# Eight-core Flamingo block: the first FFN's second products run three units behind its up products, up weights travel two units ahead, and the attention head is reordered

## The chip, the cores and the metric

The program runs on the eight cores of one Trainium2 chip. Each core computes one of the eight batch elements with its own copy of all weights; the cores exchange nothing. The time is device microseconds from start to end on the slowest core. It is given as the median of several runs.

## The reference, cut to what matters

```python
# per core: x is 128 x 256, ctx is 128 x 256
x = x + tanh(g_xattn[0]) * softmax_attention(layernorm(x), ctx, mask)      # one head, keys = values = ctx
x = x + tanh(g_ffn[0])   * moe0(layernorm(x))   # 8 experts, 256 -> 1024 -> 256, gelu, top 2, biases b1 and b2
x = x + tanh(g_xattn[1]) * sigmoid_attention(layernorm(x), ctx)
x = x + tanh(g_ffn[1])   * moe1(layernorm(x))   # 64 experts, 256 -> 176 -> 256, silu, top 6, and a shared gated one
```

Every expert is computed for every token, and a combine weight, zero for the experts not chosen, scales it. All of it is float32.

## The kernel before, in words

The experts' hidden columns are cut into 38 units of 512: units 0 to 15 are the first FFN (two units per expert), units 16 to 37 the second. Each unit has an up product (`up(v)`, 16 passes of 128x128 on TensorE in float32, L297) and a second product (`down0(v)` or `down1(v)`). The second product is made from two roundings: ScalarE writes the upper part of the unit's second weights (`upper_weights`, L482), VectorE the remainder (`lower_weights`, L608), and the hidden activations are split in the same way (`split_hidden0`, L626 and L618). In the first FFN `down0` is 12 matmuls (L323 to L325).

**Transfers.** All weights arrive through one queue that SyncE (SP) fills, in this order: x, the up weights of unit 0 (`w_first`, 512 KB), then pairs of 1024 KB, then near the middle a small gate matrix, the shared expert's up weights (768 KB) and second weights (384 KB, `sh_down`), then pairs to the end, and `w_last`. Pair v holds the second weights of unit v and the up weights of unit v + 1. Twelve pair slots exist in SBUF. `load_pair(v)` waits until a slot's up weights have been multiplied and its second weights have been split.

**First FFN.** TensorE's order is written by hand: up(0), gate, up(1), then for v from 2 to 15 up(v) and down0(v - 2), then down0(14) and down0(15). ScalarE's order in its iteration v is gelu(v), then `upper_weights` for the units of `split_in(v)`: unit v up to iteration 7, one further unit there, and after that unit v + 1. VectorE does `split_hidden0(v)`, `lower_weights` of the same units, and on even v from 4 on it adds an expert's result to x (`add_expert`, L669), the last two behind the loop with `lower_shared` (L613) between them.

**Behind the first FFN.** ScalarE's order is `upper_shared` (L487, waits for `sh_down`), a table load, `upper_weights(16)` (waits for pair 16), and only then the right half of the normalized x, `xn` (L552), and the sigmoids of the scores (L555). VectorE's order is add_expert(6), `lower_shared`, add_expert(7), statistics (L602, L603), `x_low`, the left half of `xn` (L759), `lower_weights(16)` (L608), and then the sums of the scores (L763), for which the second attention waits.

**Head.** Before the first FFN stands the first attention, a chain of short operations that goes back and forth between the engines: mean (L373), centred x (L696), scores (L383), row maximum (L702, L703), `rstd` and `score_scale` on GpSimd (L242, L254), `ctx_c` (L528) and `probs` (L531) on ScalarE, row sum, its inverse and the row's gain (L713 to L715), their spread over all partitions (L404), `probs_g` (L721), and the read-out (L408, L411). `keep_warm` (L265) multiplies zeros while TensorE has nothing else: 8 before the mean, 1 before the probabilities.

Of the kernel before, what the change touches and what calls it, by code (L numbers as in the profile page):

```python
# [50 lines left out]
WARM_START, WARM_SOFTMAX0, WARM_NORM2 = 8, 1, 2  # L51
# [35 lines left out]
def flamingo_kernel(nc, pack, b2, w_first, w_pairs, w_last, w_sh_up, w_sh_down, out):  # L87
    with ExitStack() as stack:
# [41 lines left out]

        masked = sb("masked", [P, S + 1])
# [10 lines left out]
        row_gain = sb("row_gain", [P, 1])  # L142
# [36 lines left out]
        first_up_in = sem("first_up_in")  # L179
# [5 lines left out]
        rows_turned, ctx_turned, ctx_rows_ready, gain_ready, gain_spread, probs_g_ready = (  # L185
            sem(n) for n in ("rows_turned", "ctx_turned", "ctx_rows_ready", "gain_ready", "gain_spread", "probs_g_ready"))
# [17 lines left out]
        def up_of(v):  # L204
            return weights_sb[:, (v - 1) % PAIR_SLOTS, 0:UP].rearrange("p (k f) -> p k f", k=KD)
# [7 lines left out]
        def _(sp):  # L213
            def load_pair(v):

                if v >= PAIR_SLOTS - 1:
                    sp.wait_ge(up_done, ups_through(v - PAIR_SLOTS + 1))
                if v >= PAIR_SLOTS:
                    sp.wait_ge(w_lo, v - PAIR_SLOTS + 1)
                if v < UNITS - 1:  # L220
# [4 lines left out]
            sp.dma_start(packed[:, X_T:CTX_T], pack[:, X_T:CTX_T]).then_inc(first_in, 16)
            sp.dma_start(up_of(0).rearrange("p k f -> p (k f)"), w_first).then_inc(first_up_in, 16)
# [35 lines left out]
        def _(pe):  # L262
# [136 lines left out]
            keep_warm(WARM_SOFTMAX0)  # L399
            pe.wait_ge(probs_ready, 1)  # L400
            nc.tensor.transpose(ps_b[:, 0:S], probs[:, 0:S], ident[:]).then_inc(probs_turned, 1)
            pe.wait_ge(gain_ready, 1)
            pe.wait_ge(ctx_low_ready, 1)
            nc.tensor.transpose(ps_m[:, 0:S], row_gain[:].broadcast_to([P, P]), ident[:]).then_inc(gain_spread, 1)  # L404
# [10 lines left out]
            for v in range(2, FIRST1):  # L415
# [8 lines left out]
                down0(v - 2)  # L424
# [52 lines left out]
        def _(act):  # L477
# [406 lines left out]
```

## Time and profile before

| | us |
|---|---|
| median of 3 runs | 150.71 (150.58 to 150.88) |
| the profiled execution, its own time | 150.43 |
| span of the slowest cores in it (0, 5 and 7) | 148.6 |
| spans of the others | 147.9 to 148.4 |
| TensorE busy on the page's core | 143.5 |

The span runs from a core's first to its last instruction; 1.8 us of the execution's own time lie outside it. Times in the rows are microseconds from the start of the core's span. For an operation of the trace the first number is its start, the second its duration (of the whole group where "xN" stands behind it), and in brackets stands the idle time of the engine just before it and what ended it. A float32 matmul of the program appears in the trace as two records.

### The profile page before, as it was taken

The page shows a single profiled execution, that of the slowest core. Times are in us where ns is not written, and L with a number is a line of the kernel's source. Part 1 is how long each engine was busy: PE and PEld are TensorE (multiplying, and loading weights), DVE is VectorE, ACT ScalarE, POOL GpSimd, SP SyncE. Part 2 cuts the span into 40 slices and gives each one's busy share as a digit, 9 for nine tenths or more (in the row PEclk, how much of TensorE's full clock was granted, in tenths as well). Part 3 has the DMA queues.
Part 4 walks back from the last instruction along what each step waited for, and adds up shares of the span by engine and source line. Part 5 has one row for each costly group of instructions (what it writes and reads, how often), then busy time and mean ns, then how long its engine had stood idle before and what let it go on. Part 6 is the DMA issues. An engine that isn't in the chain of part 4 may idle for free.

```text
span 148.6 us, 2934 instructions; the slowest of 8 cores (147.9 to 148.6 us)
## 1 busy us (share of the span) xinstructions
PE 143.0 (96%) x1110; PEld 136.3 (92%) x1110; DVE 111.3 (75%) x197; ACT 92.6 (62%) x169; POOL 5.1 (3%) x15
## 2 busy tenths in 40 slices
PE   7979999999999999979999999999999999999992
PEld 8869999989999999977999999999999999999992
DVE  0447999878898687867689987776777776777762
ACT  3147966656767768387659876556666556666330
POOL 2101400000000000010100000000000000000000
PEclk9999999999999999999999999999999999999999
DMA  3999999999999999999999999999999999300001
GB/s 116 241 289 322 331 342 326 326 333 353 342 324 368 326 327 333 335 346 351 329 342 349 337 337 326 309 340 337 309 329 355 335 331 352 149 0 0 4 0 35
DMA packets 6509, 41.74 MB, mean 281 GB/s; under 512 B 728, under 2 KB 1248, under 8 KB 1760
## 3 DMA queue, kind: packets, MB, share of 16 engines
q1 hardware_dynamic: 6336, 41.36, 83.7%
q10 hardware_dynamic: 160, 0.20, 0.4%
q8 instruction: 9, 0.15, 0.4%
q14 instruction: 4, 0.03, 0.1%
HBM read 41.42 MB, written 0.13 MB: 280 GB/s over the span
## 4 chain that ended last, share of the span: by engine, by line
PE 70%; DMA 19%; SPq 5%; DVE 2%; ACT 1%; issue 1%; DVEq 0%; ACTq 0%
PE ps_up L297 34%; DMA sh_down_sb<-in_w_sh_down 19%; PE ps_o L334 14%; PE ps_o L336 7%; PE ps_up L265 3%; SPq L229 2%; SPq L230 2%; PE ps_up L309 2%; PE ps_o L323 1%; PE ps_o L325 1%; PE ps_o L324 1%; SPq L221 1%; PE ps_up L357 1%; DVE sh_split L613 1%; PE ps_m L453 1%
## 5 line engine op out<-in xcount | busy, mean ns | idle before, releaser
L297 PE MATMUL ps_up<-xt,weights_sb 128*128 128x128 f32 x592 | 71.8, 275 | 0.0
L297 PEld LDWEIGHTS ps_up<-xt,weights_sb 128*128 128x128 f32 x592 | 69.1, 192 | 0.9
L608 DVE TENSOR_TENSOR split<-weights_sb,split 128x1024 fp32r<-128x1024 f32 x38 | 46.3, 1220 | 1.4 <-ACT split L482 1.1
L482 ACT ACTIVATE split<-weights_sb 128x1024 fp32r<-128x1024 f32 x38 | 40.0, 1057 | 3.1 <-DMA weights_sb<-in_w_pairs 3.1
L334 PE MATMUL ps_o<-split,hid_hi 128*128 128x512 f32 x84 | 32.0, 415 | 0.0
L618 DVE TENSOR_TENSOR hid_lo<-hid,hid_hi 128x512 fp32r<-128x512 f32 (+1 forms) x38 | 26.0, 685 | 1.0 <-ACT hid_hi L492 0.5
L515 ACT ACTIVATE act_sb<-ps_up 128x512 f32<-128x512 f32 x21 | 12.5, 596 | 19.3 <-PE ps_up L297 19.3
L504 ACT ACTIVATE hid<-ps_up,packed 128x128 f32<-128x128 f32 x60 | 17.1, 370 | 11.2 <-PE ps_up L297 11.2
L679 DVE TENSOR_TENSOR hid<-act_sb,comb_t 128x512 f32<-128x512 f32 x21 | 14.5, 692 | 12.8 <-ACT act_sb L515 12.8
L336 PE MATMUL ps_o<-split,hid_lo 128*128 128x256 f32 x84 | 23.5, 280 | 0.0
L323 PE MATMUL ps_o<-split,hid_hi 128*128 128x256 f32 x68 | 20.4, 300 | 0.0
L324 PE MATMUL ps_o<-split,hid_hi 128*128 128x256 f32 x68 | 19.2, 283 | 0.0
L325 PE MATMUL ps_o<-split,hid_lo 128*128 128x256 f32 x68 | 19.2, 283 | 0.0
L334 PEld LDWEIGHTS ps_o<-split,hid_hi 128*128 128x128 f32 x84 | 15.8, 189 | 2.9
L336 PEld LDWEIGHTS ps_o<-split,hid_lo 128*128 128x128 f32 x84 | 15.9, 190 | 0.0
L492 ACT ACTIVATE hid_hi<-hid 128x512 fp32r<-128x512 f32 (+1 forms) x22 | 13.6, 616 | 3.0 <-DVE hid L790 1.7
L323 PEld LDWEIGHTS ps_o<-split,hid_hi 128*128 128x128 f32 x68 | 13.0, 191 | 0.5 <-issue 0.3
L324 PEld LDWEIGHTS ps_o<-split,hid_hi 128*128 128x128 f32 x68 | 13.0, 191 | 0.0
L325 PEld LDWEIGHTS ps_o<-split,hid_lo 128*128 128x128 f32 x68 | 13.0, 191 | 0.0
L626 DVE CAST hid_hi<-hid 128x512 fp32r<-128x512 f32 x16 | 6.8, 425 | 5.1 <-ACT hid L504 3.0
L265 PE MATMUL ps_up<-const-float32-0.0 128*128 128x128 f32 x22 | 4.8, 387 | 0.8 <-PEq L876 0.8
L265 PEld LDWEIGHTS ps_up<-const-float32-0.0 128*128 128x128 f32 x22 | 4.3, 292 | 0.7 <-issue 0.7
(152 smaller groups left out, 85.6 us busy)
## 6 DMA issues: line engine op xcount, KB each, us to landing
weights_sb<-in_w_pairs SPq DMA_DIRECT2D x37, 1024.0 KB, 27.8
sh_up_sb<-in_w_sh_up SPq DMA_DIRECT2D x1, 768.0 KB, 29.2
weights_sb<-in_w_first SPq DMA_DIRECT2D x1, 512.0 KB, 6.0
weights_sb<-in_w_last SPq DMA_DIRECT2D x1, 512.0 KB, 23.5
sh_down_sb<-in_w_sh_down SPq DMA_DIRECT2D x1, 384.0 KB, 28.4
packed<-in_pack ACTq DMA_DIRECT2D x1, 190.0 KB, 3.6
packed<-in_pack SPq DMA_DIRECT2D x1, 128.0 KB, 3.4
out_x<-x_rows SPq DMA_DIRECT2D x1, 128.0 KB, 1.7
```

The costliest lines, as they stand in the source:

```text
L297: m = nc.tensor.matmul(dst[:, c * S:(c + 1) * S], up_of(v)[:, k, c * P:(c + 1) * P], (xr_t if v == 0 else xt)[:, k, :], start=k == 0, stop ...
L323: nc.tensor.matmul(dst, hi, weights[:, 0, cols], start=start and c == 0, stop=False)
L324: nc.tensor.matmul(dst, hi, weights[:, 1, cols], start=False, stop=False)
L325: m = nc.tensor.matmul(dst, lo, weights[:, 0, cols], start=False, stop=stop and c == CHUNKS - 1)
L334: nc.tensor.matmul(dst[:].rearrange("p (h d) -> p h d", h=2), hi, weights[:, :, cols], start=start and c == 0, stop=False)
L336: m = nc.tensor.matmul(dst[:, D:2 * D], lo, weights[:, 0, cols], start=False, stop=stop and c == chunks - 1)
L482: nc.scalar.activation(split[:, v % SPLIT_SLOTS, 0, :], down_of(v), ACT.Copy).then_inc(w_hi, 1)
L492: nc.scalar.activation(hid_hi[:, at % HID_SLOTS, 0:chunks, :], hid[:, at % 2, 0:chunks, :], ACT.Copy).then_inc(hid_hi_done, 1)
L504: m = nc.scalar.activation(hid[:, v % 2, c, :], src, ACT.Gelu_apprx_tanh, bias=packed[:, col:col + 1])
L608: nc.vector.tensor_tensor(split[:, slot, 1, :], down_of(v), split[:, slot, 0, :].bitcast(F32), ALU.subtract).then_inc(w_lo, 1)
L618: nc.vector.tensor_tensor(hid_lo[:, slot, 0:chunks, :], hid[:, at % 2, 0:chunks, :], hid_hi[:, slot, 0:chunks, :].bitcast(F32), ALU.subtra ...
L679: nc.vector.tensor_tensor(hid[:, at % 2], act_sb[:, at % 2], comb1_t[:].unsqueeze(1).broadcast_to([P, CHUNKS, S]), ALU.mult).then_inc(scal ...
```

## The change

The diff, cut to its core:

```diff
-WARM_START, WARM_SOFTMAX0, WARM_NORM2 = 8, 1, 2
+WARM_START, WARM_NORM2 = 6, 2
...
         def up_of(v):
-            return weights_sb[:, (v - 1) % PAIR_SLOTS, 0:UP].rearrange("p (k f) -> p k f", k=KD)
+            return weights_sb[:, (v - 2) % PAIR_SLOTS, 0:UP].rearrange("p (k f) -> p k f", k=KD)
...
-                if v >= PAIR_SLOTS - 1:
-                    sp.wait_ge(up_done, ups_through(v - PAIR_SLOTS + 1))
+                if v >= PAIR_SLOTS - 2:
+                    sp.wait_ge(up_done, ups_through(v - PAIR_SLOTS + 2))
...
-            sp.dma_start(up_of(0).rearrange("p k f -> p (k f)"), w_first).then_inc(first_up_in, 16)
+            for v in range(2):
+                sp.dma_start(up_of(v).rearrange("p k f -> p (k f)"), w_first[v]).then_inc(first_up_in[v], 16)
...
-            keep_warm(WARM_SOFTMAX0)
             pe.wait_ge(probs_ready, 1)
...
-            for v in range(2, FIRST1):
+            up(2)
+            for v in range(3, FIRST1):
                 up(v)
...
-                down0(v - 2)
+                down0(v - 3)
+            down0(FIRST1 - 3)
             down0(FIRST1 - 2)
             down0(FIRST1 - 1)
...
-            act.wait_ge(ctx_low_ready, 1)
-            act.wait_ge(ctx_turned, 1)
-            nc.scalar.activation(ctx_c[:], ps_a[:, 0:D], ACT.Identity, bias=ctx_low[:]).then_inc(ctx_c_ready, 1)
             act.wait_ge(max_ready, 1)
             act.wait_ge(scale_ready, 1)
             nc.scalar.activation(probs[:, 0:S], masked[:, 0:S], ACT.Exp, bias=neg_max[:], scale=score_scale[:]
                                  ).then_inc(probs_ready, 1)
+            act.wait_ge(ctx_low_ready, 1)
+            act.wait_ge(ctx_rows_ready, 1)
+            nc.scalar.activation(ctx_c[:], ctx_rows[:], ACT.Identity, bias=ctx_low[:]).then_inc(ctx_c_ready, 1)
...
+            dve.wait_ge(second_in, 16)
+            count_in(nc.vector.copy_predicated(masked[:], mask_sb, zeros))
             dve.wait_ge(rows_turned, 1)
             statistics(ps_o[1][:, 0:D])
-            dve.wait_ge(second_in, 16)
             dve.wait_ge(score0_done, 1)
-            link(nc.vector.copy_predicated(masked[:, 0:S], mask_sb, ps_o[0][:, 0:S]))
-            link(nc.vector.tensor_reduce(row_max[:], masked[:], AX_X, ALU.max))
+            link(nc.vector.tensor_tensor_reduce(masked[:], ps_o[0][:, 0:S], masked[:], 1.0, LEAST_MAX, ALU.add, ALU.max,
+                                                row_max[:]))
...
-            dve.wait_ge(ctx_c_ready, 1)
+            dve.wait_ge(ctx_turned, 1)
             nc.vector.tensor_copy(ctx_rows[:], ps_a[:, 0:D]).then_inc(ctx_rows_ready, 1)
...
-            link(nc.vector.reciprocal(row_inv[:], row_sum[:]))
-            nc.vector.tensor_tensor(row_gain[:], row_inv[:], row_gate[:], ALU.mult).then_inc(gain_ready, 1)
+            nc.vector.reciprocal(row_inv[:], row_sum[:]).then_inc(inv_ready, 1)
...
-            nc.vector.tensor_tensor(probs_g[:], probs_t[:], ps_m[:, 0:S], ALU.mult).then_inc(probs_g_ready, 1)
+            nc.vector.scalar_tensor_tensor(probs_g[:], probs_t[:], row_gate[:], ps_m[:, 0:S], ALU.mult, ALU.mult
+                                           ).then_inc(probs_g_ready, 1)
...
             lower_weights(0)
-            shift0()
             for v in range(FIRST1):
                 split_hidden0(v)
+                if v == 0:
+                    shift0()
...
-    shared = {"b2": a["L0_ffn_b2"], "w_first": w_up[0], "w_last": w_down[-1],
-              "w_pairs": np.concatenate([w_up[1:], w_down[:-1]], axis=2), "w_sh_up": w_sh_up, "w_sh_down": w_sh_down}
+    shared = {"b2": a["L0_ffn_b2"], "w_first": w_up[:2], "w_last": w_down[-2:],
+              "w_pairs": np.concatenate([w_up[2:], w_down[:-2]], axis=2), "w_sh_up": w_sh_up, "w_sh_down": w_sh_down}
```

So pair v now holds the second weights of unit v and the up weights of unit v + 2; `w_first` is two transfers of 512 KB at the start of the queue and `w_last` two at its end. The total number of bytes is the same. `up` waits for the pairs accordingly. The two matmuls that copy x into the read-out's bank move from before the transpose of the probabilities to behind the spread of the inverse. Line numbers of the changed kernel are shifted by one to three.

The order of SP's queue, whose rows are all transfers: first before, then in the changed kernel.

```order
L226 DMA weights_sb<-in_w_first 128x1024
L221 DMA weights_sb<-in_w_pairs 128x2048 x16
L229 DMA packed<-in_pack 128x128
L230 DMA sh_up_sb<-in_w_sh_up 128x1536
L231 DMA sh_down_sb<-in_w_sh_down 128x768
L221 DMA weights_sb<-in_w_pairs 128x2048 x21
L223 DMA weights_sb<-in_w_last 128x1024
```

```order
L225 DMA weights_sb<-in_w_first 128x1024 x2
L219 DMA weights_sb<-in_w_pairs 128x2048 x16
L228 DMA packed<-in_pack 128x128
L229 DMA sh_up_sb<-in_w_sh_up 128x1536
L230 DMA sh_down_sb<-in_w_sh_down 128x768
L219 DMA weights_sb<-in_w_pairs 128x2048 x20
L221 DMA weights_sb<-in_w_last 128x1024 x2
```

One more half transfer stands ahead of the sixteen pairs of the first FFN, of `sh_down` and of pair 16, and one fewer behind them.

ScalarE in the head, before the first FFN, as a piece of the difference (the names in brackets are the semaphores that an instruction waits for):

```order
 L525 ACTIVATE ctx_low<-ps_m 128x1 [waits ctx_mean_done]
-L528 ACTIVATE ctx_c<-ps_a,ctx_low 128x256 [waits ctx_turned,ctx_low_ready]
-L531 ACTIVATE probs<-masked,neg_max,score_scale 128x128 [waits scale_ready,max_ready]
+L528 ACTIVATE probs<-masked,neg_max,score_scale 128x128 [waits scale_ready,max_ready]
+L532 ACTIVATE ctx_c<-ctx_rows,ctx_low 128x256 [waits ctx_rows_ready,ctx_low_ready]
 L534 ACTIVATE probs_t<-ps_b 128x128 [waits probs_turned]
```

The exponential no longer stands behind `ctx_c`.

TensorE where the first FFN begins, from up(1) on: before, and then in the changed kernel (one `down0` begins at L323 before and at L322 now).

```order
L364 MATMUL ps_m<-packed,xr_t 128x8 x2
L297 MATMUL ps_up<-xt,weights_sb 128x128 [waits xt_ready,pair_in0]
L297 MATMUL ps_up<-xt,weights_sb 128x128 [waits xt_ready]
L297 MATMUL ps_up<-xt,weights_sb 128x128 x6
L297 MATMUL ps_up<-xt,weights_sb 128x128 [waits pair_in1]
L297 MATMUL ps_up<-xt,weights_sb 128x128 x7
L323 MATMUL ps_o<-split,hid_hi 128x256 [waits hid_lo_done,w_lo]
```

```order
L363 MATMUL ps_m<-packed,xr_t 128x8 x2
L296 MATMUL ps_up<-xt,weights_sb 128x128 [waits xt_ready,first_up_in1]
L296 MATMUL ps_up<-xt,weights_sb 128x128 [waits xt_ready]
L296 MATMUL ps_up<-xt,weights_sb 128x128 x6
L296 MATMUL ps_up<-xt,weights_sb 128x128 [waits pair_in0]
L296 MATMUL ps_up<-xt,weights_sb 128x128 x7
L296 MATMUL ps_up<-xt,weights_sb 128x128 [waits pair_in1,act_done]
L296 MATMUL ps_up<-xt,weights_sb 128x128 x7
L322 MATMUL ps_o<-split,hid_hi 128x256 [waits hid_lo_done,w_lo]
```

A third up product now stands before the first second product, and so four second products instead of three stand behind up(15).

## Rows read from the trace of the kernel before

**Rows 1.** The page: the span.

```profile
span 148.6 us, 2934 instructions; the slowest of 8 cores (147.9 to 148.6 us)
```

**Rows 2.** Core 0, timeline of the head.

```profile
0.76 3.75 PE L265 MATMUL ps_up<-const-float32-0.0 128*128 128x128 f32 x16 [0.76 <-PEq L876]
4.31 1.03 PE L373 MATMUL ps_a<-packed,mean_of 128*128 128x128 f32 x4
...
7.29 0.23 POOL L254 TENSOR_SCALAR score_scale<-rstd 128x1 f32<-128x1 f32 x1
...
7.73 0.47 ACT L528 ACTIVATE ctx_c<-ps_a,ctx_low 128x256 f32<-128x256 f32 x1 [0.45 <-PE ps_a L389]
...
8.11 0.48 ACT L531 ACTIVATE probs<-masked,neg_max,score_scale 128x128 f32<-128x128 f32 x1
...
8.94 0.16 DVE L714 RECIPROCAL row_inv<-row_sum 128x1 f32<-128x1 f32 x1
...
9.14 0.16 DVE L715 TENSOR_TENSOR row_gain<-row_inv,row_gate 128x1 f32<-128x1 f32 x1
```

**Rows 3.** The page, DMA issues: size of each, us from issue to landing.

```profile
weights_sb<-in_w_pairs SPq DMA_DIRECT2D x37, 1024.0 KB, 27.8
...
weights_sb<-in_w_first SPq DMA_DIRECT2D x1, 512.0 KB, 6.0
...
packed<-in_pack SPq DMA_DIRECT2D x1, 128.0 KB, 3.4
```

**Rows 4.** Core 0, TensorE from up(1) to the first second product.

```profile
13.66 3.82 PE L297 MATMUL ps_up<-xt,weights_sb 128*128 128x128 f32 x32
...
17.46 0.35 PE L323 MATMUL ps_o<-split,hid_hi 128*128 128x256 f32 x1
```

**Rows 5.** Core 0, stretches: busy time by engine, granted clock, DMA share, GB/s.

```profile
12.00:58.00 46.00, 45.97 (x394) 45.16 (x394) 38.95 (x68) 32.14 (x76) 2.33 (x2) 1.00 1.00 336
58.00:66.00 8.00, 7.19 (x61) 6.96 (x60) 5.88 (x10) 4.92 (x10) 0.00 (x0) 1.00 1.00 332
```

**Rows 6.** Core 0, ScalarE and VectorE where the first FFN ends.

```profile
55.60 1.06 ACT L482 ACTIVATE split<-weights_sb 128x1024 fp32r<-128x1024 f32 x1 [0.34 <-DMA weights_sb<-in_w_pairs]
...
60.57 1.14 ACT L504 ACTIVATE hid<-ps_up,packed 128x128 f32<-128x128 f32 x4 [1.03 <-PE ps_up L297]
...
62.27 0.69 DVE L618 TENSOR_TENSOR hid_lo<-hid,hid_hi 128x512 fp32r<-128x512 f32 x1
...
63.30 0.85 ACT L487 ACTIVATE sh_split<-sh_down_sb 128x768 fp32r<-128x768 f32 x1 [1.58 <-DMA sh_down_sb<-in_w_sh_down]
...
64.25 0.96 DVE L613 TENSOR_TENSOR sh_split<-sh_down_sb,sh_split 128x768 fp32r<-128x768 f32 x1 [0.89 <-ACT sh_split L487]
65.12 0.48 DVE L669 SCALAR_TENSOR_TENSOR x_rows<-ps_o,comb,x_rows 128x256 f32<-128x256 f32 x1
```

**Rows 7.** Core 0, from pair 16's landing to the score sums.

```profile
65.90 1.06 ACT L482 ACTIVATE split<-weights_sb 128x1024 fp32r<-128x1024 f32 x1 [0.45 <-DMA weights_sb<-in_w_pairs]
...
67.23 1.22 DVE L608 TENSOR_TENSOR split<-weights_sb,split 128x1024 fp32r<-128x1024 f32 x1
...
68.52 0.85 DVE L763 TENSOR_REDUCE score_sum<-score 128x1 f32<-128x256 f32 x2
```

**Rows 8.** Core 1, the first two of these operations.

```profile
65.28 1.06 ACT L482 ACTIVATE split<-weights_sb 128x1024 fp32r<-128x1024 f32 x1 [1.62 <-DMA weights_sb<-in_w_pairs]
...
66.62 1.22 DVE L608 TENSOR_TENSOR split<-weights_sb,split 128x1024 fp32r<-128x1024 f32 x1
```

**Rows 9.** Cores 1 and 6: span and mean granted TensorE clock.

```profile
core 1: 148.0 us, clock 0.999
...
core 6: 147.9 us, clock 0.999
```

**Rows 10.** Core 6, the mean's matmuls.

```profile
4.25 0.61 PE L373 MATMUL ps_a<-packed,mean_of 128*128 128x128 f32 x4
```

More of the change, by code:

```diff
@@ L129, in flamingo_kernel @@
         rstd = sb("rstd", [P, 1])
-        masked = sb("masked", [P, S + 1])
+        masked = sb("masked", [P, S])
         zeros = nc.const_aps.tensor(0.0, (P, P), F32)
@@ L141, in flamingo_kernel @@
         row_inv = sb("row_inv", [P, 1])
-        row_gain = sb("row_gain", [P, 1])
         row_gate = sb("row_gate", [P, 1])
@@ L178, in flamingo_kernel @@
             sem(n) for n in ("first_in", "second_in", "gate1_in", "b2_in", "sh_up_in", "sh_down_in", "stored"))
-        first_up_in = sem("first_up_in")
+        first_up_in = [sem(f"first_up_in{v}") for v in range(2)]
         pair_in = [sem(f"pair_in{s}") for s in range(PAIR_SLOTS)]
@@ L184, in flamingo_kernel @@
         xn_ready = [sem(f"xn_ready{k}") for k in range(KD)]
-        rows_turned, ctx_turned, ctx_rows_ready, gain_ready, gain_spread, probs_g_ready = (
-            sem(n) for n in ("rows_turned", "ctx_turned", "ctx_rows_ready", "gain_ready", "gain_spread", "probs_g_ready"))
+        rows_turned, ctx_turned, ctx_rows_ready, inv_ready, inv_spread, probs_g_ready = (
+            sem(n) for n in ("rows_turned", "ctx_turned", "ctx_rows_ready", "inv_ready", "inv_spread", "probs_g_ready"))
         x_turned, x_kept, mean_spread, rstd_spread = (
@@ L286, in up @@
                 dst = free_bank(task)
-                if v == 0:
-                    pe.wait_ge(first_up_in, 16)
+                if v < 2:
+                    pe.wait_ge(first_up_in[v], 16)
                 else:
-                    pe.wait_ge(pair_in[(v - 1) % PAIR_SLOTS], 16 * ((v - 1) // PAIR_SLOTS + 1))
+                    pe.wait_ge(pair_in[(v - 2) % PAIR_SLOTS], 16 * ((v - 2) // PAIR_SLOTS + 1))
                 for c in range(CHUNKS):
@@ L394, in _ @@
                 nc.tensor.matmul(ps_up[k][:, 0:S], ident[:], xc_t[:, k, :], start=True, stop=False)
+            pe.wait_ge(probs_ready, 1)
+            nc.tensor.transpose(ps_b[:, 0:S], probs[:, 0:S], ident[:]).then_inc(probs_turned, 1)
+            pe.wait_ge(inv_ready, 1)
+            pe.wait_ge(ctx_low_ready, 1)
+            nc.tensor.transpose(ps_m[:, 0:S], row_inv[:].broadcast_to([P, P]), ident[:]).then_inc(inv_spread, 1)
             pe.wait_ge(var_ready, 1)
@@ L398, in _ @@
                 nc.tensor.matmul(ps_o[1][:, k * P:(k + 1) * P], x_in_t[:, k, :], ident[:], start=k == 0, stop=False)
-            keep_warm(WARM_SOFTMAX0)
[L400 to L404, printed above, removed]
             pe.wait_ge(probs_g_ready, 1)
@@ L685, in lower_hidden1 @@
                 lower_hidden(at, chunks)
-            nc.vector.memset(masked[:, 0:S], NEG)
-            nc.vector.memset(masked[:, S:S + 1], LEAST_MAX)
+            nc.vector.memset(masked[:], NEG)
             nc.vector.memset(probs[:, S:S + 1], LEAST_SUM)
@@ L713, in _ @@
             link(nc.vector.tensor_reduce(row_sum[:], probs[:], AX_X, ALU.add))
[L714 to L715 removed]
+            nc.vector.reciprocal(row_inv[:], row_sum[:]).then_inc(inv_ready, 1)
             dve.wait_ge(probs_t_ready, 1)
[L720 to L721 removed]
+            dve.wait_ge(inv_spread, 1)
+            nc.vector.scalar_tensor_tensor(probs_g[:], probs_t[:], row_gate[:], ps_m[:, 0:S], ALU.mult, ALU.mult
+                                           ).then_inc(probs_g_ready, 1)
             dve.wait_ge(read0_done, 1)
```

5 lines of the change are left out of this document (2 added, 3 removed).

## The prediction

> **What bounds the kernel now.** I read the page first. It gives a span of 148.6 us [rows 1], and the profiled execution took 150.43 us, so 1.83 us lie outside the span; this execution is 0.28 us under the median of 150.71. I make the sum against 150.43 and come back to the 0.28 at the end. Then I split the span into stretches. From 12 to 58 us TensorE is busy 45.97 of 46.00 us, and the DMA engines have a share of 1.00 in the same stretch, at 336 GB/s; from 58 to 66 us TensorE falls to 7.19 of 8.00 while the DMA share is still 1.00, at 332 GB/s [rows 5]. So two things run at their limit side by side. A unit costs one pair of 1024 KB (1.049 MB), which is 3.12 us at 336 GB/s, and TensorE takes about 3.2 us for one: in the first FFN the stream gains next to nothing on TensorE, and what is put into it early stays in it.
>
> The third view is the timeline of ScalarE and VectorE at the end of the first FFN, on each core. On core 0 `upper_shared` waits 1.58 us for `sh_down`, which lands at 63.30. `lower_shared` follows at 64.25, and the last `add_expert` at 65.12, 1.82 us after the landing [rows 6]. It is queued behind `lower_shared` on VectorE, so on this core the stream already sets when x is finished. A little later pair 16 lands at 65.90. Its `upper_weights` takes 1.06 us, and VectorE's `lower_weights(16)` could use it from 66.96 and starts at 67.23: 0.27 us of slack. The score sums start at 68.52, directly behind it [rows 7], and the second attention hangs on them. On core 1 pair 16 lands at 65.28, is rounded by 66.34, and `lower_weights(16)` starts at 66.62: 0.28 us of slack [rows 8]. So the chain that ends the kernel passes this point with next to no room, on several cores, and behind it TensorE has no idle time to give.
>
> **The change part by part, core 0.**
>
> The head. The mean starts at 4.31 behind 16 records of zeros that take 3.75 us, 0.234 each. Twelve end at 0.76 + 2.81 = 3.57 [rows 2]. x then has to be there: issued at 0.73, landing after 3.4, so 4.13 [rows 3]. Gain 4.31 - 4.13 - 0.03 = 0.15 us. The exponential starts at 8.11, but its last real input, `score_scale`, ends at 7.29 + 0.23 = 7.52; in between ScalarE did `ctx_c` from 7.73 on [rows 2]. With the order turned it starts at about 7.75 (0.2 us behind `neg_max` and `score_scale`): gain 0.35. `ctx_c` now runs while TensorE and VectorE turn and sum the probabilities. `row_gain` goes: from the start of the inverse to the start of the gain are 0.20 us [rows 2], all on the chain. The fused add-and-maximum isn't in this trace. It costs no less than one of the two operations it replaces, whose starts lie 0.34 us apart, and no more than both together; its result is awaited along with `rstd` and `score_scale`, which come no earlier, so either bound changes nothing. The two matmuls that copy x move into TensorE's wait for `probs_g`; if that cover were gone they would cost 0.6 us at most. Sum of the head: 0.15 + 0.35 + 0.20 = 0.70 us earlier.
>
> The first second product. 32 records of up products, 0.112 each when dense (3.57 us from 13.66), would let it start at 17.23; it starts at 17.46 [rows 4]. A third up product covers this wait: gain 0.23 us. Everywhere else in the FFN TensorE doesn't wait, so three units of distance instead of two have nothing to remove. Together the front could give 0.93 us.
>
> The stream. Two first transfers instead of one put 512 KB, 0.524 MB, ahead of the sixteen pairs, of `sh_down` and of pair 16. The queue is never dry (a pair lands 27.8 us after its issue [rows 3], some nine pairs deep), so slot waits that come a unit later don't matter and the shift is bytes by rate: 0.524 / 336 = 1.56 us, at 332 GB/s 1.58 [rows 5]. Up weights come earlier by the same amount, but nobody waited for them. Second weights, `sh_down` and pair 16 come 1.56 us later, by the clock and not relative to the work, so a head that is done sooner doesn't bring them sooner.
>
> - Pair 14 lands at 55.60 [rows 6], so 57.16 after. Pair 15 is one pair later, 60.28. ScalarE rounds it by 61.34 and has gelu(15), which can no longer run ahead of it, done at 62.5. Add 0.48 for an expert's sum and 1.1 to 1.2 for the hidden split (its second half is 0.69 [rows 6]): 64.2. down0(15) with its 12 matmuls of 0.12 ends near 65.7. Alone this would put the last `add_expert` at 65.8.
> - `sh_down` lands at 63.30 + 1.56 = 64.86. With the same 1.82 us behind it the last `add_expert` starts at 66.68 instead of 65.12: 1.56 us later. This path ends later than the one above, and later by 2.5 us than TensorE could have been (65.12 - 0.93 = 64.19).
> - Pair 16 lands at 67.46, is rounded by 68.52, so `lower_weights(16)` starts at about 68.55 against 67.23: 1.32 us later. The `sh_down` path gives 67.23 + 1.56 = 68.79, and is the later of the two.
>
> From there on the order is unchanged and TensorE is dense, so core 0 ends 1.56 us later: 148.56 + 1.56 = 150.12. Core 1: pair 16 at 66.84, rounded by 67.90, `lower_weights(16)` 67.93 instead of 66.62 [rows 8], span 148.0 + 1.3 = 149.3 [rows 9]. The slowest is core 0, and the sum is 150.43 + 1.56 = 151.99 us. The landing on core 0 was the latest of eight; were core 1 the slowest it would be 149.3 + 1.83 = 151.1. The median of runs lies 0.28 above the profiled one, which pushes the other way. I take **151.9 us**, with 151.1 to 152.6 as this case's own range.
>
> **The rivals.**
>
> *The stream's shift stays hidden, and the front's gain arrives.* It would need pair 16 and `sh_down` on time, and so a stream faster by 1.3 us over the 65 us up to there, 2%, on all cores. Against it: 0.27 and 0.28 us of slack on cores 0 and 1, and a DMA share of 1.00. For it: landings differ among cores by more than a microsecond (the waits 0.45 and 1.62 us [rows 7, 8]), and an execution without a profile may stream faster. Then 150.43 - 0.93 = 149.5, or up to 150.3 where half is eaten. It decides where the shift of the latest core stays under its slack.
>
> *Gain and loss cancel.* If the shift comes to 0.3 us or so on the slowest core, as where its landing is 1 us earlier than core 0's was, the time stays within 0.2% of 150.7 (150.4 to 151.0).
>
> *TensorE's clock rises later.* With four records of zeros fewer, TensorE has a gap of 4.13 - 3.57 = 0.56 us before the mean. On core 0 the mean's four records take 1.03 us [rows 2], on core 6 0.61 us [rows 10], with the same program: those are the 1.2 and the 2.4 GHz level, and the level rose at different times, though the mean granted clock is given as 0.999 or 1.000 for every core [rows 9]. Core 6's span is 147.9 [rows 9] against core 0's 148.6. A later rise would cost up to that difference, 0.7 us, or twice it if the head's read-out stays at the lower level too: without the stream's shift 149.5 + 0.7 to 1.4 = 150.2 to 150.9. With the shift it is hidden, since core 0 then waits 2.5 us for `sh_down` anyway.
>
> The Trainium skill ("TensorE: Matmul & The Clock Gate", the part on the HAM clock gate) says that the throttled state is the default, that activity releases it, and that the moment varies from run to run. By that rule fewer zeros can only hold the release back, and the time would be the 150.2 to 150.9 just worked out instead of 149.5; the different durations on cores 0 and 6 agree with a moment that varies.
>
> *The stream stalls the FFN itself.* If the rate is under 320 GB/s on a core, down0 units wait as well and the sum passes 152.6.
>
> **How the numbers follow.** Chances: stream-bound behind the first FFN, 0.62; hidden shift, 0.18; cancelling, 0.10; clock alone, 0.06 (half of it within 0.2%, half faster); stalls in the FFN, 0.04. About 0.2%, 0.3 us, is what a measurement of this kernel can tell from no change. Slower: 0.62 + 0.04 = 0.66. Same: 0.10 + 0.03 = 0.13. Faster: 0.18 + 0.03 = 0.21. The range for 8 in 10 runs from 149.7, inside the hidden case, to 152.9.
>
> **What would show it.** Right: on ScalarE a wait for `sh_down` of 2.5 us or more on core 0's like, `upper_weights(16)` 1.5 us later than 65.90, the last `add_expert` 1.8 us behind the landing of `sh_down`, a head that reaches up(0) 0.5 to 0.9 us earlier, and no gap before the first second product. Wrong: `sh_down` landing before 62, or `lower_weights(16)` starting earlier than 67.2. What would make me wrong above all is a stream whose rate is not fixed by bytes, or slow landings on core 0 that were chance.

## Result and the profile after

| | changed kernel | before |
|---|---|---|
| median of 6 runs each, us | 151.82 (151.42 to 152.59) | 150.62 (150.54 to 150.88) |
| ratio | 1.0091, 95% interval 1.0073 to 1.0109 | |
| profiled execution, us | 151.77 | 150.43 |
| spans, us | 148.4 to 150.0 | 147.9 to 148.6 |

The changed kernel is slower by 0.9%, 1.2 us; the prediction was 151.9. An execution in which one die lags at a lower clock, or which lies over 1.5% above the fastest of its kernel, is left out of the ratios here and below, but not out of the medians. The page's line, against [rows 1], is now of core 1:

```profile
span 150.0 us, 2921 instructions; the slowest of 8 cores (148.4 to 150.0 us)
```

I read this trace core by core. The table is put together from the timelines: the start of the mean and of up(0) on TensorE, the landings of pair 15 and of `sh_down` (the start of the ScalarE operation that waited for them), the start of the last `add_expert`, and what released it.

| core | mean | up(0) | pair 15 | sh_down | last add_expert, set by | span |
|---|---|---|---|---|---|---|
| 0 | 3.59 | 10.20 | 59.69 | 63.16 | 65.64, pair 15 | 148.8 |
| 1 | 4.77 | 13.18 | 59.60 | 63.61 | 66.68, TensorE | 150.0 |
| 2 | 3.77 | 10.54 | 59.21 | 63.25 | 65.15, pair 15 | 148.4 |
| 4 | 4.25 | 12.34 | 60.62 | 63.67 | 66.57, pair 15 | 149.8 |
| 5 | 3.78 | 10.38 | 58.98 | 64.00 | 65.83, sh_down | 149.0 |

Cores 3, 6 and 7 are like core 1: up(0) at 12.69 to 12.91, TensorE busy without a gap up to the last product, spans 149.6 to 149.8. On core 2 the two paths of the stream end almost together: the one from pair 15 5.94 us behind its landing, at 65.15, and the one from `sh_down` 1.83 us behind its own, which would be 65.08. From the last `add_expert` to the end of the span are 83.2 to 83.5 us on every core, before and now, so what delays it delays the end by as much. The landing of pair 16 decides nowhere. So there are three different things to see.

**The stream's shift.** Core 5, ScalarE and VectorE at the end of the first FFN, against [rows 6, 7]:

```profile
64.00 0.85 ACT L487 ACTIVATE sh_split<-sh_down_sb 128x768 fp32r<-128x768 f32 x1 [2.93 <-DMA sh_down_sb<-in_w_sh_down]
66.77 1.06 ACT L482 ACTIVATE split<-weights_sb 128x1024 fp32r<-128x1024 f32 x1 [0.62 <-DMA weights_sb<-in_w_pairs]
64.95 0.96 DVE L613 TENSOR_TENSOR sh_split<-sh_down_sb,sh_split 128x768 fp32r<-128x768 f32 x1 [1.67 <-ACT sh_split L487]
65.83 0.48 DVE L669 SCALAR_TENSOR_TENSOR x_rows<-ps_o,comb,x_rows 128x256 f32<-128x256 f32 x1
67.93 1.22 DVE L608 TENSOR_TENSOR split<-weights_sb,split 128x1024 fp32r<-128x1024 f32 x1
69.22 0.85 DVE L766 TENSOR_REDUCE score_sum<-score 128x1 f32<-128x256 f32 x2
```

The wait for `sh_down` is 2.93 us, and the last `add_expert` stands 1.83 us behind its landing, as in [rows 6]. Core 5 is the only one of the eight that this path sets. Over eight cores `sh_down` landed at 61.9 on average before and lands at 63.5 now; pair 16 at 65.0 before and 66.6 now. The shift is 1.6 us. On core 0 it can't be seen, since its `sh_down` had landed 1.4 us later than the average before: 63.30 then, 63.16 now.

**A wait that nobody had forecast.** Core 4, the three engines between pair 15 and the last `add_expert`:

```profile
60.62 1.06 ACT L482 ACTIVATE split<-weights_sb 128x1024 fp32r<-128x1024 f32 x1 [1.88 <-DMA weights_sb<-in_w_pairs]
61.72 1.23 DVE L608 TENSOR_TENSOR split<-weights_sb,split 128x1024 fp32r<-128x1024 f32 x1 [1.69 <-ACT split L482]
62.86 0.48 DVE L669 SCALAR_TENSOR_TENSOR x_rows<-ps_o,comb,x_rows 128x256 f32<-128x256 f32 x1
63.39 0.39 PE L322 MATMUL ps_o<-split,hid_hi 128*128 128x256 f32 x1 [0.47 <-DVE x_rows L669]
66.57 0.48 DVE L669 SCALAR_TENSOR_TENSOR x_rows<-ps_o,comb,x_rows 128x256 f32<-128x256 f32 x1 [0.66 <-PE ps_o L324]
```

Pair 15 lands at 60.62. VectorE waits for its rounding with `lower_weights(15)`, and expert 5's sum into x is queued behind that. `down0(14)` writes the accumulator which that sum reads, so TensorE waits for pair 15 although it needs nothing of it yet. From the landing to the last `add_expert` are 5.95 us, on core 0 too (59.69 to 65.64), and 5.94 on core 2. TensorE's idle time here is 1.69 us on core 0, 0.86 on core 2, 0.79 on core 5, 0.47 on core 4.

**TensorE's clock.** Core 1, TensorE in the head; then core 0, against [rows 2]:

```profile
0.76 2.90 PE L264 MATMUL ps_up<-const-float32-0.0 128*128 128x128 f32 x12 [0.76 <-PEq L879]
4.77 1.20 PE L372 MATMUL ps_a<-packed,mean_of 128*128 128x128 f32 x4 [1.10 <-DMA packed<-in_pack]
...
9.37 1.06 PE L393 MATMUL ps_up<-xc_t,ident 128*128 128x128 f32 x4
...
13.18 1.05 PE L296 MATMUL ps_up<-xr_t,weights_sb 128*128 128x128 f32 x8
```

```profile
0.77 2.90 PE L264 MATMUL ps_up<-const-float32-0.0 128*128 128x128 f32 x12 [0.77 <-PEq L879]
3.59 1.19 PE L372 MATMUL ps_a<-packed,mean_of 128*128 128x128 f32 x4
...
6.91 0.61 PE L393 MATMUL ps_up<-xc_t,ident 128*128 128x128 f32 x4
...
10.20 1.54 PE L296 MATMUL ps_up<-xr_t,weights_sb 128*128 128x128 f32 x12
```

The same four records (L393) take 1.06 us on core 1 and 0.61 on core 0: the 1.2 and the 2.4 GHz level. I read the level in the head from such durations alone, since the granted clock of the profile reads 1.00 there on both cores. On core 1 x landed late, TensorE stood idle for 1.10 us behind the twelve records of zeros, and the lower level lasted into the read-out of the attention, until 12 to 13 us. On cores 3, 4, 6 and 7 the idle time was 1.30, 0.58, 0.44 and 0.79 us, and they too read L393 at 1.06 and begin up(0) at 12.3 to 12.9. Cores 0, 2 and 5, where x was there, begin up(0) at 10.20 to 10.54; before, the eight cores began it at 10.62 to 11.33. The stretch in question on core 1, against [rows 5]:

```profile
58.00:66.00 8.00, 8.00 (x70) 8.00 (x69) 5.61 (x9) 5.19 (x11) 0.00 (x0) 1.00 1.01 338
```

TensorE (the second figure) has no gap left. Had its clock risen early, pair 15 would have set the last `add_expert` at 59.60 + 5.95 = 65.55, not 66.68. In this execution the slowest core is late by the clock; but core 4 ends only 0.2 us before it, and is set by the stream.

The runs without a profile show a fourth thing. In two of the six (152.59 and 152.20 us) a slowest core, with a span of 150.7 and 150.3 us, has a mean granted clock of 0.989, which no core has in the profiled run (0.998 or more). e6 below shows what such a figure goes with: a fall of the clock behind the wait for expert 5's sum.

### The profile page after: what moved, and what is told of

Its sections match the earlier page's. It is cut to its first block, busy times and chain, and to the rows that moved or that the text cites. A ratio compares the mean times of both kernels' runs of the same rounds, so it can differ in the third digit from the quotient of the medians.

```text
span 150.0 us, 2921 instructions; the slowest of 8 cores (148.4 to 150.0 us)
## 1 busy us (share of the span) xinstructions
PE 144.6 (96%) x1104; PEld 138.2 (92%) x1104; DVE 111.3 (74%) x196; ACT 92.3 (62%) x169; POOL 5.1 (3%) x15
## 4 chain that ended last, share of the span: by engine, by line
PE 94%; DMA 3%; DVE 1%; issue 0%; POOL 0%; DVEq 0%
PE ps_up L296 44%; PE ps_o L333 13%; PE ps_o L335 7%; PE ps_o L322 6%; PE ps_o L323 5%; PE ps_o L324 5%; DMA packed<-in_pack 3%; PE ps_up L308 2%; PE ps_a L372 1%; PE ps_up L356 1%; PE ps_a L388 1%; PE ps_o L382 1%; PE ps_up L406 1%; PE ps_m L453 1%; PE ps_o L402 1%; PE ps_up L393 1%
## 5 line engine op out<-in xcount | busy, mean ns | idle before, releaser
L322 PE MATMUL ps_o<-split,hid_hi 128*128 128x256 f32 x68 | 20.3, 298 | 0.0
L323 PE MATMUL ps_o<-split,hid_hi 128*128 128x256 f32 x68 | 19.2, 282 | 0.0
L322 PEld LDWEIGHTS ps_o<-split,hid_hi 128*128 128x128 f32 x68 | 12.9, 190 | 0.4 <-issue 0.3
L323 PEld LDWEIGHTS ps_o<-split,hid_hi 128*128 128x128 f32 x68 | 13.0, 191 | 0.0
L324 PEld LDWEIGHTS ps_o<-split,hid_lo 128*128 128x128 f32 x68 | 12.9, 190 | 0.0
L669 DVE SCALAR_TENSOR_TENSOR x_rows<-ps_o,comb,x_rows 128x256 f32<-128x256 f32 x8 | 3.8, 479 | 1.3 <-PE ps_o L324 1.3
L241 POOL TENSOR_TENSOR rstd<-mean_var,minus_half 128x1 f32<-128x1 f32 x4 | 2.2, 555 | 63.1 <-DVE mean_var L603 63.1
```

The costliest lines, as they stand in the source:

```text
L322: nc.tensor.matmul(dst, hi, weights[:, 0, cols], start=start and c == 0, stop=False)
L323: nc.tensor.matmul(dst, hi, weights[:, 1, cols], start=False, stop=False)
L324: m = nc.tensor.matmul(dst, lo, weights[:, 0, cols], start=False, stop=stop and c == CHUNKS - 1)
```

## The experiments

Each was timed in five rounds against the kernel before: 151.54 us in the first four (23 runs), 151.49 in the next four (22), 151.48 in the last four (35), on chips where the kernel before is 0.9 us slower than on the first. Line numbers move by one to six among the variants.

**e1_zeros8.** The changed kernel with eight zeros at the start again.

```diff
-WARM_START, WARM_NORM2 = 6, 2
+WARM_START, WARM_NORM2 = 8, 2
```

> The changed kernel with 8 zeros at the start again instead of 6; all else is the change. Clock theory (fewer zeros leave TensorE idle before the mean, and its clock then rises at 12 to 13 us instead of 4 to 6.5): no core starts up(0) later than 11.2, all cores have the 0.61 us form of the early groups of four by 6.5 us, and the spans fall to 149.3 or less. Stream theory alone (my prediction's): the time stays at 1.007 or more of before, since pair 16 and sh_down still land 1.6 us late. Both together: 1.002 to 1.006, the 148.4 to 149.0 of the cores whose clock rose early in the changed kernel.

Measured: 153.94, ratio 1.0142 (1.0078 to 1.0205). Seven of eight cores begin up(0) by 11.8, core 2 at 13.5, and spans are 149.5 to 151.3: giving the clock back doesn't give the time back. `sh_down` lands at 64.5 to 66.1, and on the slowest core, 2, the last `add_expert` follows it as forecast, 66.13 to 67.95. In this run no core's mean clock is under 0.998. In the other five (153.64 to 154.20 us, against 153.05) one to six cores have 0.986 to 0.989, so a part of the 1.4% goes with the fall of the clock in mid-kernel that e6 shows.

**e2_before_zeros6.** The kernel before, with six zeros.

```diff
-WARM_START, WARM_SOFTMAX0, WARM_NORM2 = 8, 1, 2
+WARM_START, WARM_SOFTMAX0, WARM_NORM2 = 6, 1, 2
```

> The kernel before with 6 zeros at the start instead of 8 and nothing else. Clock theory: on cores where x lands after 4.0 us the clock rises at 11 to 13 us, up(0) starts up to 2 us later than 11.1, and the time is 1.005 to 1.012 of before. Stream theory: the stream is untouched, so 0.998 to 1.001.

Measured: 152.54, ratio 1.0035 (0.9996 to 1.0075): the interval just includes no change, though the medians are 0.66% apart. Its slowest core, 6, shows the price in place:

```profile
4.15 1.19 PE L373 MATMUL ps_a<-packed,mean_of 128*128 128x128 f32 x4 [0.49 <-DMA packed<-in_pack]
...
13.47 1.50 PE L297 MATMUL ps_up<-xr_t,weights_sb 128*128 128x128 f32 x12
```

Its span is 150.7, the others' 148.1 to 149.5. Four other cores had an idle time of 0.23 to 0.98 us before the mean and yet read the records of L394 at 0.61: an idle time makes the late clock possible and not certain.

**e3_new_order_old_stream_zeros8.** The changed kernel, with the old transfers and eight zeros.

```diff
-WARM_START, WARM_NORM2 = 6, 2
+WARM_START, WARM_NORM2 = 8, 2
...
-            for v in range(2):
-                sp.dma_start(up_of(v).rearrange("p k f -> p (k f)"), w_first[v]).then_inc(first_up_in[v], 16)
+            sp.dma_start(up_of(0).rearrange("p k f -> p (k f)"), w_first).then_inc(first_up_in, 16)
...
-              "w_pairs": np.concatenate([w_up[2:], w_down[:-2]], axis=2), "w_sh_up": w_sh_up, "w_sh_down": w_sh_down}
+              "w_pairs": np.concatenate([w_up[1:], w_down[:-1]], axis=2), "w_sh_up": w_sh_up, "w_sh_down": w_sh_down}
```

> The changed kernel with the transfers of before (one first transfer, pair v with the up weights of unit v + 1) and 8 zeros; the head's new order and the three units of distance stay. Stream theory: pair 16 lands near 65.0 again, the front's gain of 0.5 to 0.9 us arrives, 0.994 to 0.997. Clock theory alone: the same as the run with 8 zeros and the new transfers. If the old stream is itself the limit on cores where it lands late (core 0 of before had 0.27 us of slack), the gain is cut to 0.3 us, 0.998.

Measured: 151.64, ratio 1.0016 (0.9995 to 1.0036). Without the new transfers the slowdown is gone. The head's gain of 0.5 to 0.9 us doesn't arrive, and the traces show one reason: on all eight cores TensorE waits for up weights between 17 and 26 us, 0.21 to 1.42 us in all. Three units of distance ask for them earlier, and the old transfers don't bring them earlier.

**e4_before_new_stream_distance3.** The complement: the kernel before, with only the new transfers and the third unit of distance.

```diff
-            sp.dma_start(up_of(0).rearrange("p k f -> p (k f)"), w_first).then_inc(first_up_in, 16)
+            for v in range(2):
+                sp.dma_start(up_of(v).rearrange("p k f -> p (k f)"), w_first[v]).then_inc(first_up_in[v], 16)
...
-            for v in range(2, FIRST1):
+            up(2)
+            for v in range(3, FIRST1):
...
-                down0(v - 2)
+                down0(v - 3)
+            down0(FIRST1 - 3)
```

> The kernel before, its head and 8 zeros untouched, with the new transfers and the three units of distance. Stream theory: pair 16 and sh_down land 1.6 us later than before, 1.005 to 1.010. Clock theory: the clock rises as before, 1.000 or a little less.

Measured: 154.13, ratio 1.0144 (1.0087 to 1.0202). The new transfers with the third unit carry the slowdown without the new head; e5 tells the two apart. Here too the clock has a part: five of the six runs have two or three cores at 0.986 to 0.989, and the only one without took 152.84 us.

**e5_before_extra_512k.** The kernel before, with one more transfer of 512 KB, into a tile that nothing reads, behind the first; beside it only a wait for this transfer behind the last store.

```diff
             sp.dma_start(up_of(0).rearrange("p k f -> p (k f)"), w_first).then_inc(first_up_in, 16)
+            sp.dma_start(extra_sb[:], w_first).then_inc(extra_in, 16)
...
+            sp.wait_ge(extra_in, 16)
```

> The kernel before, unchanged in every engine's work, with one more transfer of 512 KB right behind the first one, into a tile that nothing reads. Stream theory: sh_down and pair 16 land 1.5 to 1.7 us later than in the kernel before on the same chip, and the time is 1.006 to 1.014 of before, as for the new transfers with the old head. If only the new pairing of weights or the three units of distance mattered: 0.999 to 1.001.

Measured: 153.12, ratio 1.0103 (1.0069 to 1.0137). The bytes alone do it, without a new order, and without the fall of the clock: in the seven runs behind the ratio no core is under 0.997. Core 1:

```profile
64.59 0.84 ACT L491 ACTIVATE sh_split<-sh_down_sb 128x768 fp32r<-128x768 f32 x1 [1.47 <-DMA sh_down_sb<-in_w_sh_down]
66.42 0.48 DVE L673 SCALAR_TENSOR_TENSOR x_rows<-ps_o,comb,x_rows 128x256 f32<-128x256 f32 x1
20.30 2.02 PE L301 MATMUL ps_up<-xt,weights_sb 128*128 128x128 f32 x16 [1.16 <-DMA weights_sb<-in_w_pairs]
```

The last `add_expert` is again 1.83 us behind `sh_down`. On the slowest core, 3, `sh_down` lands at 66.13 and the last `add_expert` starts at 67.95; cores 4 and 5 are set the same way, cores 0, 2 and 7 by pair 15, core 6 by TensorE. The third row is a side effect that the changed kernel doesn't have: the up weights come later too, and TensorE waits 1.16 us for them near the start; on core 1 the end was set by `sh_down` anyway.

**e6_change_zeros8_shup_late.** The changed kernel with eight zeros, and the shared expert's up weights (768 KB) sent behind pair 16, so that `sh_down` and pair 16 come early.

```diff
-            sp.dma_start(sh_up_sb[:].rearrange("p k f -> p (k f)"), w_sh_up).then_inc(sh_up_in, 16)
...
+                if v == FIRST1:
+                    sp.dma_start(sh_up_sb[:].rearrange("p k f -> p (k f)"), w_sh_up).then_inc(sh_up_in, 16)
```

> The changed kernel with 8 zeros, and the shared expert's up weights (768 KB, used at 71 us) sent behind pair 16 instead of ahead of sh_down. Stream theory: sh_down and pair 16 land 2.3 us earlier than in the changed kernel with 8 zeros, no wait of ScalarE for them reaches the chain, and the time falls from 1.014 to between 0.994 and 1.002 of before; what is left is pair 15, which still lands late. If the loss lies elsewhere in the change, 1.01 or more stays.

Measured: 154.04, ratio 1.0153 (1.0117 to 1.0190). The expectation failed, and my theory in the form "`sh_down` and pair 16" with it. `sh_down` did land about 2.4 us earlier than in e1 (61.8 to 63.1), but pair 15 stands ahead of both and was not helped. Core 4, from pair 15 on:

```profile
61.45 1.06 ACT L483 ACTIVATE split<-weights_sb 128x1024 fp32r<-128x1024 f32 x1 [1.46 <-DMA weights_sb<-in_w_pairs]
62.54 1.23 DVE L609 TENSOR_TENSOR split<-weights_sb,split 128x1024 fp32r<-128x1024 f32 x1 [1.25 <-ACT split L483]
63.68 0.48 DVE L670 SCALAR_TENSOR_TENSOR x_rows<-ps_o,comb,x_rows 128x256 f32<-128x256 f32 x1
64.21 0.38 PE L323 MATMUL ps_o<-split,hid_hi 128*128 128x256 f32 x1 [2.87 <-DVE x_rows L670]
65.03 0.28 PE L323 MATMUL ps_o<-split,hid_hi 128*128 128x256 f32 x1
65.87 0.41 PE L325 MATMUL ps_o<-split,hid_lo 128*128 128x256 f32 x1
68.43 0.41 PE L325 MATMUL ps_o<-split,hid_lo 128*128 128x256 f32 x1
68.88 0.48 DVE L670 SCALAR_TENSOR_TENSOR x_rows<-ps_o,comb,x_rows 128x256 f32<-128x256 f32 x1 [2.15 <-PE ps_o L325]
```

TensorE waits 2.87 us for expert 5's sum, and 1.2 us after it is back its records go from 0.28 to 0.41 us: the clock fell to the lower level, for 3 us, in the middle of the product. The stretch shows it too (the third figure from the end is the granted clock):

```profile
66.00:67.00 1.00, 1.00 (x7) 1.00 (x6) 0.73 (x1) 0.95 (x1) 0.00 (x0) 0.50 1.12 371
```

Cores 5 and 6 show the same behind waits of 3.36 and 2.07 us, and the spans of the three are 151.9 to 152.2 with a mean clock of 0.986 to 0.989. The other five waited 1.6 to 2.2 us, kept the clock and end at 149.7 to 150.3: on them pair 15's path alone costs about a microsecond. In the four runs behind the ratio one to five cores have 0.989. In e4 the clock is 0.989 on cores 5 and 6, the two slowest, behind waits of 1.73 and 2.47 us for the same sum.

**e7_new_order_old_stream_zeros8_shup_late.** e3's order and transfers, with e6's late shared up weights.

```diff
-            sp.dma_start(sh_up_sb[:].rearrange("p k f -> p (k f)"), w_sh_up).then_inc(sh_up_in, 16)
...
+                if v == FIRST1:
+                    sp.dma_start(sh_up_sb[:].rearrange("p k f -> p (k f)"), w_sh_up).then_inc(sh_up_in, 16)
```

> New head, three units of distance, 8 zeros, the transfers' pairing of before, and the shared up weights behind pair 16. Stream theory: neither pair 15 nor sh_down nor pair 16 is awaited on the chain, and the front's whole gain of 0.5 to 0.9 us arrives: 0.993 to 0.997 of before. Otherwise 1.000 to 1.002 as with the shared weights in their old place.

Measured: 151.20, ratio 0.9979 (0.9957 to 1.0001). About 0.3 us arrive, not the 0.5 to 0.9 that I had expected. As in e3 TensorE waits for up weights near the start, on seven cores, 0.38 to 1.42 us in all. Core 0, the slowest:

```profile
22.17 2.02 PE L296 MATMUL ps_up<-xt,weights_sb 128*128 128x128 f32 x16 [1.22 <-DMA weights_sb<-in_w_pairs]
```

Its pair 15 lands at 59.91 and would have let the last `add_expert` start at 65.86; TensorE makes it 66.31.

**e8_new_head_only_zeros8_shup_late.** The same with distance 2, and VectorE's `shift0` back in its old place: of the change only the head's new order is left.

```diff
-            up(2)
-            for v in range(3, FIRST1):
+            for v in range(2, FIRST1):
...
-                down0(v - 3)
-            down0(FIRST1 - 3)
+                down0(v - 2)
```

> As the run before it but with two units of distance: only the head's new order, 8 zeros and the shared up weights behind pair 16. My sum gives three units 0.23 us (the wait before the first second product), so this should lie 0.001 to 0.002 above it; if the third unit matters to late landings of pair 15 too, more than that; if it costs (four second products behind the last up product), below it.

Measured: 150.69, ratio 0.9956 (0.9932 to 0.9981), the best of the study along with e11. The third unit of distance doesn't gain 0.1 to 0.2% as I had expected; the step from e7 to e8 points the other way by 0.23%, with intervals that overlap. The traces show what it costs: with two units TensorE waits for up weights on one core only (0.27 us), with three it did on seven. Even so the stream is not out of the way: on all eight cores the last `add_expert` starts 5.93 to 5.95 us behind the landing of pair 15, which is the path of core 4 above.

**e9_e6_expert_sum_first.** e6, with the experts' sums from iteration 8 on moved ahead of `lower_weights` on VectorE.

```diff
                 split_hidden0(v)
...
+                if v > B2_STEP and v % PER_EXPERT0 == 0:
+                    add_expert(v // PER_EXPERT0 - 2)
...
-                if v >= 2 * PER_EXPERT0 and v % PER_EXPERT0 == 0:
+                if 2 * PER_EXPERT0 <= v <= B2_STEP and v % PER_EXPERT0 == 0:
```

> The changed kernel with 8 zeros and the late shared up weights, and on VectorE, from iteration 8 on, the expert's sum placed ahead of lower_weights instead of behind it. Theory from the trace of that kernel without the edit: TensorE stands idle for 2.9 us at 61 us because down0(14) waits for expert 5's sum, which is queued behind the wait for pair 15, and then falls to the 1.2 GHz level. If so, the idle stretch shrinks under 2 us, no core shows a mean clock under 0.995, and the time falls from 1.015 to 1.002 to 1.009. If the third unit of distance or the new pairing costs in another way, 1.012 or more stays.

Measured: 151.78, ratio 1.0024 (0.9992 to 1.0055), against e6's 1.0153. Spans of the profiled run are 148.7 to 149.4, all clocks at least 0.997; in two of the other eleven runs one core has 0.975 and 0.978. Core 4:

```profile
60.80 1.06 ACT L483 ACTIVATE split<-weights_sb 128x1024 fp32r<-128x1024 f32 x1 [1.25 <-DMA weights_sb<-in_w_pairs]
60.76 0.48 DVE L670 SCALAR_TENSOR_TENSOR x_rows<-ps_o,comb,x_rows 128x256 f32<-128x256 f32 x1
61.30 0.38 PE L323 MATMUL ps_o<-split,hid_hi 128*128 128x256 f32 x1
64.39 0.36 PE L323 MATMUL ps_o<-split,hid_hi 128*128 128x256 f32 x1 [1.41 <-DVE hid_lo L619]
66.10 0.48 DVE L670 SCALAR_TENSOR_TENSOR x_rows<-ps_o,comb,x_rows 128x256 f32<-128x256 f32 x1 [0.46 <-PE ps_o L325]
```

Expert 5's sum no longer waits for pair 15, `down0(14)` begins at 61.30, and only `down0(15)` waits (1.41 us). From pair 15's landing to the last sum are 5.30 us instead of 5.95.

**e10_e8_zeros6 and e11_e8_zeros9.** e8 with six, and with nine, zeros: the clock's price with the old transfers and early `sh_down`.

```diff
-WARM_START, WARM_NORM2 = 8, 2
+WARM_START, WARM_NORM2 = 6, 2
```

> The version with the new head, two units of distance, the old pairing and the late shared up weights (0.9956 of before with 8 zeros), now with 6 zeros. Clock theory: with the stream out of the way, late clocks (11 to 13 us) show in the slowest core, 1.5 to 2.5 us, so 1.003 to 1.012. If 6 zeros were as good as 8: 0.993 to 0.997.

> The same with 9 zeros, 0.45 us more than 8. Clock theory: cores on which x lands after 4.3 us have a shorter gap, but those have risen early with 8 already, so 0.995 to 0.999; if the mean simply starts 0.45 us later on the slowest core, 0.9975 to 0.999.

Measured: six zeros 151.69, ratio 1.0014 (0.9991 to 1.0038); nine 150.80, ratio 0.9960 (0.9940 to 0.9981). Against e8's 0.9956 two zeros fewer cost 0.6%, 0.9 us, less than the 1.003 to 1.012 of before that I had expected; a ninth changes nothing. Cores of e10:

```profile
core 1: 149.8 us, clock 0.998
core 2: 149.0 us, clock 1.000
core 3: 147.6 us, clock 0.998
core 4: 147.7 us, clock 1.000
core 5: 149.8 us, clock 0.998
```

Cores 1 and 5 are those where the zeros ended before x was there (mean at 4.29 and 4.25 behind a gap) and up(0) began at 12.8; core 3 began it at 9.82. The earlier start is real on some cores, and the slowest core pays.

**e12_before_shup_late.** The kernel before, with only the shared up weights behind pair 16.

```diff
-            sp.dma_start(sh_up_sb[:].rearrange("p k f -> p (k f)"), w_sh_up).then_inc(sh_up_in, 16)
...
+                if v == FIRST1:
+                    sp.dma_start(sh_up_sb[:].rearrange("p k f -> p (k f)"), w_sh_up).then_inc(sh_up_in, 16)
```

> The kernel before with only the shared up weights behind pair 16. If the kernel before already loses to the stream on this chip (core 0 did by 0.2 us in its trace), 0.997 to 0.999; if the head's new order makes up all of the gain, 1.000. The gain of the new head alone is then the difference to 0.9956, and should be 0.3 to 0.5 us.

Measured: 151.24, ratio 0.9984 (0.9962 to 1.0005). So of e8's 0.44% about 0.16% are the later transfer and 0.28% the head's order; each step by itself is near the limit of what five rounds tell.

## Why the prediction was right, and where it wasn't

**What bounds the kernel: right.** One more half transfer at the head of the queue costs 0.9 to 1.4% in four kernels (e1, e4, e5, the changed one), and taking it out (e3) removes the loss. Of this 1.0% is the bytes alone (e5). What e1 and e4 show above that goes with the clock's fall in mid-kernel: their single runs without it, 153.05 and 152.84 us, are 1.0% and 0.9% above the kernel before. That fall stands nowhere in the prediction.

**The shift of the stream: right in size.** Forecast 1.56 us from bytes by rate, measured 1.6 on the average of eight cores for `sh_down` and for pair 16. The 1.82 us from `sh_down` to the last `add_expert` held as well (1.83), on core 5, and on the slowest cores of e1 and e5. But of the signs that I named, the wait of 2.5 us or more for `sh_down` shows on core 5 alone (2.93; 0.96 to 1.96 on the others), and `upper_weights(16)` 1.5 us later than 65.90 on core 4 alone (67.56).

**The sum was put on the wrong core.** I took core 0 because it ended last, and shifted its `sh_down` from 63.30 to 64.86. It landed at 63.16: its lateness had belonged to that execution, which the prediction named as a danger and yet used for the sum. Core 0 ends 0.2 us later, not 1.56; cores 1 and 4 end last. That the total came out near is luck in part: the slowest core was late by 1.1 us for a reason that the sum had at nothing, the clock, and core 4, 0.2 us before it, by a late landing of pair 15.

**The path of pair 15: missed.** The prediction let it reach the last `add_expert` 5.5 us behind the landing and called it covered; it takes 5.95, since expert 5's sum, and through it `down0(14)`, stands behind `lower_weights(15)`. It sets cores 0, 2 and 4, where the forecast path sets one. e6 showed that removing `sh_down`'s delay alone doesn't help, and e9 that this queueing, with the fall of the clock that it brought, was 1.3% of e6.

**The clock: a rival wrongly called hidden.** I had written that behind the stream a late rise costs nothing, since core 0 waits 2.5 us anyway, and that its price is 0.7 to 1.4 us. Up(0) began 1.5 to 2.5 us later on these five cores than on the same cores before, on four of them more than the wait could cover: on core 1 TensorE ends 66.68 - 65.55 = 1.13 us behind the stream. Without the stream's shift the median price is 0.9 us (e10 against e8), inside the range that I gave; that it showed on core 1 in spite of the shift was the error. How the two share the 1.2 us of the median can't be told from a single trace. e1 didn't have the late clock and was still slower, by 1.4% on its chip, so the late rise isn't needed for the loss.

The Trainium skill ("TensorE: Matmul & The Clock Gate", the part on the HAM clock gate) says that activity releases the lower state and that the moment varies from run to run. The traces agree, as far as the cores of one execution can show it: in the kernel before all cores multiply the same zeros without an idle time, and the mean's four records behind them take from 0.61 us (core 6) to 1.06 (cores 3, 5 and 7).

**The head: the total right on some cores, its terms not.** x earlier by 0.15 was the row of one core; it is 0.72 on core 0 and nothing on core 1. The new order was to give 0.55 and gives 0.35. Core 4 of e8, then core 6 of the kernel before (its mean is in [rows 10]), both at the upper level from the mean on:

```profile
4.08 0.61 PE L372 MATMUL ps_a<-packed,mean_of 128*128 128x128 f32 x4
5.16 0.35 DVE L696 COPY_PREDICATED_SCALAR masked<-packed,const-float32-0.0 128x128 f32 x1
6.87 0.23 POOL L253 TENSOR_SCALAR score_scale<-rstd 128x1 f32<-128x1 f32 x1
7.20 0.49 ACT L526 ACTIVATE probs<-masked,neg_max,score_scale 128x128 f32<-128x128 f32 x1 [0.57 <-POOL score_scale L253]
8.71 0.35 DVE L720 SCALAR_TENSOR_TENSOR probs_g<-probs_t,row_gate,ps_m 128x128 f32<-128x128 f32 x1 [0.50 <-PE ps_m L398]
10.10 1.54 PE L296 MATMUL ps_up<-xr_t,weights_sb 128*128 128x128 f32 x12
```

```profile
6.80 0.22 POOL L254 TENSOR_SCALAR score_scale<-rstd 128x1 f32<-128x1 f32 x1
7.62 0.48 ACT L531 ACTIVATE probs<-masked,neg_max,score_scale 128x128 f32<-128x128 f32 x1
9.30 0.29 DVE L721 TENSOR_TENSOR probs_g<-probs_t,ps_m 128x128 f32<-128x128 f32 x1 [0.49 <-PE ps_m L404]
10.62 1.54 PE L297 MATMUL ps_up<-xr_t,weights_sb 128*128 128x128 f32 x12
```

Counted from the mean, `score_scale` comes at 2.79 instead of 2.55, because the masking that was moved ahead of the statistics (0.35 us) delays them. The exponential starts at 3.12 instead of 3.37: 0.25 gained where I had 0.35. The gain in one step fewer is 0.20, as forecast, `probs_g` with three operands gives 0.06 of it back, and 0.04 are spread over the other steps. Up(0) comes 6.02 behind the mean instead of 6.37.

**The third unit of distance: no gain.** The wait of 0.23 before the first second product is gone from the trace, but e7 is not faster than e8. With the old transfers the third unit brings waits for up weights instead (e3, e7). With the new ones those waits are gone from the changed kernel's trace (in e4's, two cores still have 0.41 and 0.71 us), at the price of the half transfer ahead of everything else. "Nothing to remove" elsewhere held, and the 0.23 us could not be found in the time.

## What to carry to other kernels

A transfer moved to the front of a saturated queue delays everything behind it by its bytes over the rate, here still 60 us later; look for the consumers with the least slack, and follow what is queued behind each of them on its engine, down to sums that only free an accumulator. With several cores, make the sum for the worst draw of a landing and not for the core that happened to end last. Before shortening a filler in front of a wait, read the wait on every core: the cores whose data comes late decide.

## What the hardware showed

- An idle time of 0.44 to 1.30 us behind 2.90 us of zeros went with a lower level until about 12 to 13 us on five of eight cores; up(0) began 1.5 to 2.5 us later on them, more than the idle time itself. It isn't bound to happen: in e2 one core of five with an idle time of 0.23 to 0.98 us kept the lower level so long.
- The level fell in mid-kernel behind waits of 2.07 to 3.36 us on three cores of e6 and 1.73 and 2.47 us on two of e4 (records of 0.28 us became 0.41), and did not behind 2.16 us on another core of e6, nor behind 2.76 us on core 4 of e1. The fall came 0.8 to 1.5 us after work had resumed in e6, and at once on core 6 of e4. The length of the wait alone doesn't decide it.
- The fused add-and-maximum is two operations on VectorE, 0.29 and 0.08 us for 128x128, the second starting 0.22 behind the first.
- x's 128 KB, the first transfer of the queue, was there by 3.59 us on core 0 and at 4.96 on core 3 in the changed kernel's one execution, by the starts of the mean.
